# Scan stage: the next tile's step projections one unit earlier, and bf16 ones in the softplus sum

### What is the reference?

```python
dts = jnp.einsum('bkrl,kdr->bkdl', x_dbl[:, :, :R], dt_projs_weight)
...
delta = jax.nn.softplus(dts + dt_projs_bias[None, :, :, None])
...
def step(h, inp):
    ut, dt, bt, ct = inp
    dA = jnp.exp(dt[..., None] * A)
    h = dA * h + (dt * ut)[..., None] * bt[:, :, None, :]
    y = jnp.sum(h * ct[:, :, None, :], axis=-1)
    return (h, y)
```

### What was edited?

The projections of the next tile's steps go behind units 2, 6, 10, 14 in TensorE's list, where they stood behind units 3, 7, 11, 15; ScalarE's list keeps its places. The two tiles of the first term of the softplus sum are bf16; they hold only 0 and 1. The code that uses both is otherwise the same.

```diff
-    STEPS_AT = (3, 7, 11, 15)
+    STEPS_AT = (2, 6, 10, 14)
     RAW_AT = (6, 10, 14, 18)
...
-        pick = a.sb("pick", [P, P])
-        ones = a.sb("ones", [P, HF])
+        pick = a.sb("pick", [P, P], BF16)
+        ones = a.sb("ones", [P, HF], BF16)
```

### What did one profiled run look like?

How to read it: one execution, slowest core, us unless ns; L and a number is a source line. 1 busy time by engine, 2 the same in 40 slices (tenths; PEclk the granted TensorE clock), 3 DMA queues, 4 the chain that set the end, 5 groups by cost and what they waited for, 6 DMA issues and landing times. The chain is left out here.

```text
span 7974.6 us, 82976 instructions
## 1 busy us (share of the span) xinstructions
PE 6539.4 (82%) x27725; PEld 3974.6 (50%) x27762; DVE 5707.2 (72%) x4670; ACT 4472.4 (56%) x4663; POOL 4241.2 (53%) x1818
## 2 busy tenths in 40 slices
PE   8997777777777777777777777989778889799998
PEld 3434565555555555555655554434344434345554
DVE  5545999999999999999999996421399479303551
ACT  1116777777777777777777773201388345103550
POOL 0005999999989999998999993100000058100000
PEclk9998998889999898998989898999899989899999
DMA  2121111111111111111111113101311100122112
GB/s 85 61 74 42 56 59 56 58 59 59 57 56 59 56 57 60 60 56 56 61 53 61 58 56 135 63 21 42 42 32 30 44 4 0 41 71 67 46 41 75
DMA packets 192738, 432.98 MB, mean 54 GB/s; under 512 B 70635, under 2 KB 75243, under 8 KB 192188
## 3 DMA queue, kind: packets, MB, share of 16 engines
q1 hardware_dynamic: 192396, 428.64, 16.6%
HBM read 341.15 MB, written 87.43 MB: 54 GB/s over the span
## 5 line engine op out<-in xcount | busy, mean ns | idle before, releaser
L700 POOL TENSOR_TENSOR scan_g<-scan_b_row,scan_dtu 128x1024 f32<-128x1024 f32 x1536 | 3590.8, 2379 | 338.6 <-PE scan_states L475 325.3
L711 DVE TENSOR_TENSOR_SCAN scan_dA<-scan_dA,scan_g 128x1024 f32<-128x1024 f32 x768 | 1758.3, 2289 | 206.4 <-ACT scan_dA L636 203.6
L636 ACT ACTIVATE scan_dA<-scan_delta,scan_a_par 128x1024 f32<-128x1024 f32 x1536 | 1702.8, 1117 | 310.4 <-DVE scan_g L711 286.3
L711 DVE TENSOR_TENSOR_SCAN scan_g<-scan_dA,scan_g 128x1024 f32<-128x1024 f32 x768 | 1743.4, 2270 | 96.7 <-ACT scan_dA L636 96.7
L475 PE MATMUL scan_states<-scan_ident,scan_g 128*128 128x128 f32 x6144 | 974.2, 310 | 816.9 <-DVE scan_prod L717 805.8
L475 PEld LDWEIGHTS scan_states<-scan_ident,scan_g 128*128 128x128 f32 x6144 | 823.6, 162 | 1084.3 <-issue 1057.6
L475 PE MATMUL scan_states<-scan_ident,scan_back 128*128 128x128 f32 x6144 | 947.8, 305 | 168.4 <-ACT scan_back L597 164.8
L597 ACT ACTIVATE scan_back<-scan_dA 128x1024 f32<-128x1024 f32 x769 | 786.4, 1023 | 517.3 <-DVE scan_dA L711 514.7
L475 PEld LDWEIGHTS scan_states<-scan_ident,scan_back 128*128 128x128 f32 x6144 | 810.8, 158 | 407.4 <-ACT scan_back L597 298.8
L690 POOL TENSOR_TENSOR scan_dtu<-scan_delta,scan_xc 128x1024 f32<-128x1024 f32 x96 | 252.5, 2630 | 675.3 <-ACT scan_delta L594 670.6
L1500 DVE TENSOR_REDUCE att_top<-att_ps_s 128x1 f32<-128x1024 f32 x320 | 390.7, 1221 | 245.7 <-PE att_ps_s L1401 212.0
(11 more groups left out here) (196 smaller groups left out, 8469.3 us busy)
## 6 DMA issues: line engine op xcount, KB each, us to landing
scan_b_row<-xdbl_dram SPq DMA_DIRECT2D x384, 512.0 KB, 3.6
scan_xc<-xc_dram SPq DMA_DIRECT2D x25, 512.0 KB, 3.2
y_dram<-scan_yt SPq DMA_DIRECT2D x25, 512.0 KB, 5.5
z_dram<-pin_zt SPq DMA_DIRECT2D x24, 512.0 KB, 2.7
xc_dram<-pin_xc SPq DMA_DIRECT2D x24, 512.0 KB, 4.0
out_y<-y_dram SPq DMA_DIRECT2D x4, 3072.0 KB, 11.1
out_z<-z_dram SPq DMA_DIRECT2D x4, 3072.0 KB, 12.4
proj_o<-o SPq DMA_DIRECT2D x8, 1536.0 KB, 6.6
```

Source lines behind the costliest of these rows:

```text
L636: act.activation(dA[i % 2][:], delta[:, s, k], ACT.Exp, scale=a_par[:, s, k * NS + n:k * NS + n + 1]).then_inc(exp_ready, 1)
L700: pool.tensor_tensor(turned(unit) if k % 2 else plain(unit), plain(b_row[:, n % 2]), plain(dtu[:, k]), ALU.mult).then_inc(g_ready, 1)
L711: v.tensor_tensor_scan(x if k % 2 else y, x, y, 0.0, ALU.mult, ALU.add).then_inc(scanned, 1)
```

### What were the times without the change?

| what | value |
|---|---|
| time, median of 3 | 7981.97 us (7977.33 to 7986.4) |
| profiled execution, its span | 7976.43 us, 7974.6 us |
| granted TensorE clock, mean | 0.925 |
| TensorE matmuls (PE) busy | 6539.4 us, 82% |
| VectorE (DVE) busy | 5707.2 us, 72% |
| ScalarE (ACT) busy | 4472.4 us, 56% |
| GpSimd (POOL) busy | 4241.2 us, 53% |
| scans into `dA` (odd units), L711 | 768, 2289 ns each; 206.4 us idle before them, 203.6 of it until ScalarE's decay |
| scans into `g` (even units), L711 | 768, 2270 ns each; 96.7 us idle before them, all until ScalarE's decay |

### What did the forecast say?

VectorE was taken to set the pace in the scan stage, losing mostly to ScalarE. The sum was 7982 - 31 = 7951 us, with almost nothing for the bf16 term; predicted 7950 us, between 7924 and 7974.

### Did it help?

The kernel now needs 0.87% less time.

The changed kernel takes 7907.66 us (median; 7906.2 to 7915.54) against 7984.18 us of the kernel before beside it (7977.33 to 7987.13): ratio 0.9913, 95% interval 0.9901 to 0.9925, 76.5 us faster.

A forecast was written before the change was run, and what follows sets the result against it.

The forecast's parts named there:

- 24 x (0.54 + 3 x 0.25) = 31 us: VectorE's odd scans behind ScalarE's four `ysum` reads per tile: losses of 0.54 and three times 0.25 us vanish, 31 us.
- TensorE isn't what VectorE waits for there: At the softplus sum's first term: shorter bf16 matmuls don't relieve VectorE, so almost nothing was counted.
- The bf16 ones: Softplus sum's first term: matmuls of 186.1 us shortened by an estimated half, one pass not two; gain almost nothing.
- The feared loss: Transposes behind the first projection end 1.88 us later; at low clock the product waits 1.7 us, 41 us lost, 7992 us.
- The upper bound of 81 us: ScalarE's wait for TensorE before the 96 first reads of `ysum`, 81.2 us in all, as the most to be won.

### Why was the prediction right in direction and too small?

**Main cause.** The projections, one unit earlier, took away ScalarE's wait for them (81.2 to 3.3 us), and with it the late start of the odd scan behind each of ScalarE's four reads. That is 52 of the 70 us by which the profiled execution got shorter. With the projections alone moved the kernel took 7919.18 us against 7981.35, and the same places gave the same 52 us.

**The step that was mis-sized: "24 x (0.54 + 3 x 0.25) = 31 us".** The prediction sized the four losses behind ScalarE's reads by the idle times of one tile. The mechanism was right, the size wasn't: over all tiles the four losses were 0.68, 0.42, 0.65 and 0.33 us on average, 50 us and not 31, and the shorter odd scans gave 2.5 us more. Two things failed.

- An idle time of 0.25 us stood for a loss of 0.33 us: the distance of scan starts there was 2.52 us, and without the wait it is 2.19 us. A scan's record lasts some 2.27 us, so scans without a wait overlap by 0.08 us in the trace, and the idle time leaves that out. This constant loss makes 31 us (24 x 4 x 0.327); that it equals the forecast is chance.
- Other tiles lost more, 18 us in all. Of these 8 us fell at the first read, in 19 tiles, where the projection took its usual 1.88 us and ScalarE waited longer for it; why it came later there wasn't tested. The other 10 us fell at five reads in four tiles, where the granted clock was half during all or part of the projection: it took 3.0 to 3.6 us, and each of these reads lost 2.0 to 2.9 us.

The kernel before, the third projection in one of these four tiles, with a ScalarE wait of 3.20 us; the last line is the busy table over the projection, with the granted clock of 0.50 third from its end:

```profile
1593.65 3.62 PE L468 MATMUL scan_ysum<-scan_xd,scan_wdt 80*128 80x512 f32 x4
...
1597.31 1.11 ACT L581 ACTIVATE scan_t_u<-scan_ysum,scan_bd 128x1024 f32<-128x1024 f32 x1 [3.20 <-PE scan_ysum L468]
...
1593.65:1597.27 3.62, 3.62 (x6) 1.40 (x6) 3.62 (x3) 0.45 (x1) 3.62 (x3) 0.50 0.89 262
```

**The step that was missed: VectorE's wait for TensorE.** The prediction said of the bf16 term that "TensorE isn't what VectorE waits for there", and its sum had no term for such a wait anywhere. But in 23 of 24 tiles of the kernel before VectorE waited some 1.8 us for TensorE's transposes at unit 57, 40 units behind the last projection, while the clock had stood at 0.50 behind a TensorE gap of 1.92 us. After the change it stands at 1.00 there and the wait is short: 38 us won. Against it stand 27 us at units 33 and 49, where the same now happens in 10 and 6 tiles. So the clock gave 11 us more in balance. Nobody had forecast these 11 us, and that they came as a gain was luck.

That the fall of the clock behind the gap makes this wait was shown by filling the gap of the old kernel with 0.9 us of TensorE's own later work: the gap was 1.05 us, the clock stayed at 1.00, the wait was gone in all tiles, and the kernel took 7928.51 us against 7981.35. The gap alone doesn't make the clock fall: the changed kernel has the same gap of 1.9 us in all 24 tiles, and the clock stays at 1.00 behind it.

The Trainium skill, "TensorE: Matmul & The Clock Gate", section "HAM oscillation — how this bites in real kernels", says that a long enough wait between bursts of matmuls lets the clock drop, and the next burst starts at half rate. The trace agrees on what the half rate costs: 16 matmuls took 3.53 us behind the gap at 0.50 and 1.91 us at 1.00.

**The bf16 ones.** The prediction counted them as almost nothing, and alone they gave 7974.03 us, a ratio of 0.9990 (0.9981 to 1.0000). Beside the moved projections they can't be told from nothing either: the ratio was 0.9924 (0.9907 to 0.9941) without them and 0.9913 (0.9901 to 0.9925) with them. The saving was taken as an estimated half of the term's time, one pass of two; it was more, 1.88 us for the pair before and 0.59 us after, and it won no time that shows. The Trainium skill, "FP8 and Floating Point Precision", "TensorE Precision Notes", gives four passes to a true FP32 matmul. The trace shows a factor of 3.2 between these two durations, which overlap with their neighbours at both ends; that is more than the prediction's two passes and less than four, and no run counts passes. The ones alone took the wait from unit 57 to unit 49: an earlier gap was 1.95 us long with them, not 0.97, and the clock fell behind it. With the projections moved, the wait at unit 57 stood in 10 tiles without the ones and in none with them; but with them waits came up at units 33 and 49, and without them at unit 40 in 11 tiles.

**The feared loss** was that the transposes pushed behind the first projection come too late for the product. They hardly do: the distance behind which that product stands rose by 0.02 us on average, 0.4 us in all. The upper bound of 81 us, ScalarE's whole wait, held for what it bounds: the projections gave 52 us. The gain of 76.5 us can't be set against it, as part of it came from elsewhere.

**What stays open.** Behind the same gap of 1.9 us the clock fell in 23 tiles of one kernel, in 10 of the one with only the projections moved, and in none of the changed one or of the one with only the bf16 ones. With a memset of 0.485 us more per tile on VectorE it fell in all 24. What decides this isn't shown.

### What carries over to other kernels?

Where one engine hands a result to the next in a fixed list, place the producer so that it ends before the consumer comes to it, and size the gain by the distance between starts of the pacing engine over all tiles: one tile, and idle times, gave 31 us where 52 were to be had. Look too for gaps of TensorE in front of a dense stretch whose end is waited for: work that can run in the gap (one product of 0.9 us here, worth 53 us) may be worth more than taking work away (the bf16 ones alone, worth nothing that shows).

### What did the runs show of the hardware that was not expected?

- A TensorE gap of 1.9 us was followed by a stretch at a granted clock of 0.50 in 23 of 24 tiles, and VectorE lost some 1.7 us where it next waited for TensorE. With 1.05 us of gap in that place the clock stayed at 1.00 in all tiles. In the changed kernel it stayed at 1.00 behind the same gap of 1.9 us too.
- Transposes alone ran at the full clock: in the changed kernel, in the 3.30 us from 2027.0 us on, 32 matmuls, all of them 128x128 f32 transposes, had a granted clock of 1.00.
- Less work for TensorE can open a gap and so cost time: with the ones in bf16 alone, the first term was 1.3 us shorter and a wait of 1.8 us came up seven units later.
